# Two GNN layers on 64 small graphs: new orders of the steps on four engines, waits that follow the producer's order, and six stores

## The diff under test

All lists but that of the loads are new. Within them the pairs are no longer in sequence: PE makes `s3` for pairs 1, 0, 3, 2 and `x1` for 1, 0, 3, 2, for example, where it was 0, 1, 2, 3. So that a wait still means the right pair, a wait now counts turns in the list of the engine that produces (`turns_of`). `out` becomes one step for each graph, with a semaphore for each, and the stores become a list with six stores (two pairs and four graphs) where there were five (three pairs and two graphs). The operations themselves, their shapes and their number are the same. The diff, cut to its core; the other waits change in the way of those shown.

```diff
-STORE_ORDER = (0, 1, 2)
+STORE_ORDER = """
+pair:1 graph:4 graph:5 pair:0 graph:7 graph:6
+"""
 SP_ORDER = """
 x:0 x:1 first:0 weight:w1 adj:1 weight:w2 x:2 adj:2 weight:w3 x:3 adj:3 qk:0 qk:1 b3:0 weight:wv
 """
 PE_ORDER = """
-warm:13 zT:0/0 zT:1/1 o1:0/2 o1:1/3 s2:0/4 s2:1/5 o2:0/6 zT:2/7 o2:1/0 m:0/1 o1:2/2 zT:3/3 s3:0/4 s2:2/5 s3:1/6 x1:0/7
-o1:3/2 o2:2/0 m:1 x1:1/4 s2:3/3 s3:2/5 h2T:0/7 o2:3/6 x1:2/2 t:0/0 s3:3/1 h2T:1/4 agg:0/3 x1:3/5 agg:1/7 v:0/6 h2T:2/2
-t:1/1 t:2/4 h2T:3/5 turn_w:0/3 agg:2/0 v:1/7 agg:3/2 turn_p:0/1 t:3/3 v:2/0 v:3/5 turn_w:1/1 v:4/2 v:5/4 turn_p:1/6
-v:6/7 v:7/3
+warm:13 zT:0/0 zT:1/1 o1:0/2 o1:1/3 s2:0/4 zT:2/5 s2:1/6 o2:0/7 o2:1/0 zT:3/1 o1:2/2 o1:3/3 m:0/4 s3:1/5 s3:0/6 x1:1/1
+s2:3/7 m:1 o2:3/0 s2:2/2 x1:0/3 s3:3/5 o2:2/1 h2T:1/7 x1:3/6 agg:1/4 h2T:0/0 s3:2/3 t:1/2 x1:2/5 agg:0/1 h2T:3/6 t:0/7
+t:3/4 v:0/3 agg:3/0 h2T:2/5 agg:2/1 turn_w:0/6 t:2/7 v:1/2 v:3/0 turn_p:0/5 turn_w:1/1 v:2/6 v:4/4 turn_p:1/7 v:5/5
+v:7/0 v:6/1
 """
 ACT_ORDER = """
-h:0 h:1 zT_hi:0 zT_hi:1 o1:0 o1:1 s2:0 h:2 s2:1 zT_hi:2 o2:0 h:3 o1:2 o2:1 s3_hi:0 zT_hi:3 s3_hi:1 s2:2 o1:3 o2:2
-m_hi:0 h2:0 h2m_hi:0 s2:3 s3_hi:2 h2T_hi:0 o2:3 h2:1 h2m_hi:1 s3_hi:3 h2T_hi:1 h2:2 agg:0 h2m_hi:2 h2T_hi:2 agg:1 h2:3
-h2m_hi:3 exp:0 h2T_hi:3 agg:2 p_col:0 agg:3 scale_v:0 exp:1 p_col:1
+h:0 h:1 zT_hi:0 zT_hi:1 o1:0 o1:1 h:2 zT_hi:2 s2:0 s2:1 h:3 zT_hi:3 o2:0 o2:1 o1:2 o1:3 s3_hi:1 s3_hi:0 s2:3 m_hi:0
+o2:3 h2:1 h2m_hi:1 s2:2 s3_hi:3 o2:2 h2:0 h2T_hi:1 h2T_hi:0 h2m_hi:0 s3_hi:2 agg:1 h2:3 agg:0 h2T_hi:3 h2m_hi:3 h2:2
+h2m_hi:2 h2T_hi:2 agg:3 agg:2 exp:0 p_col:0 exp:1 scale_v:0 p_col:1
 """
 DVE_ORDER = """
-stats1:0 aggr1:0 stats1:1 shift1:0 aggr1:1 aT_hi:0 shift1:1 w_hi:w1 w_lo:w1 zT_lo:0 w_hi:w2 zT_lo:1 stats1:2 aT_hi:1
-o1_hi:0 o1_lo:0 aggr1:2 o1_hi:1 o1_lo:1 shift1:2 stats1:3 w_hi:w3 aT_hi:2 aggr1:3 shift1:3 zT_lo:2 w_hi:wv o2_hi:0
-o1_hi:2 o2_hi:1 o1_lo:2 s3_lo:0 zT_lo:3 x1:0 stats2:0 s3_lo:1 aT_hi:3 o1_hi:3 aggr2:0 o1_lo:3 o2_hi:2 shift2:0 m_lo:0
-x1:1 stats2:1 aggr2:1 h2m_lo:0 s3_lo:2 shift2:1 h2T_lo:0 o2_hi:3 x1:2 stats2:2 h2m_lo:1 aggr2:2 s3_lo:3 shift2:2
-h2T_lo:1 x1:3 stats2:3 aggr2:3 weigh:0 shift2:3 h2T_lo:2 weigh:1 h2m_lo:2 least:0 h2m_lo:3 p_row:0 h2T_lo:3 weigh:2
-weigh:3 least:1 p_row:1 out:1 out:2 out:3
+stats1:0 aggr1:0 stats1:1 aggr1:1 shift1:0 shift1:1 w_hi:w1 w_lo:w1 zT_lo:0 w_hi:w2 stats1:2 zT_lo:1 aggr1:2 aT_hi:2
+o1_hi:0 o1_lo:0 shift1:2 aT_hi:1 o1_hi:1 stats1:3 w_hi:w3 aggr1:3 o1_lo:1 aT_hi:3 aT_hi:0 zT_lo:2 shift1:3 zT_lo:3
+o2_hi:0 o2_hi:1 o1_hi:3 o1_lo:3 s3_lo:1 o1_hi:2 x1:1 o1_lo:2 stats2:1 s3_lo:0 aggr2:1 m_lo:0 w_hi:wv shift2:1 o2_hi:3
+x1:0 stats2:0 aggr2:0 s3_lo:3 shift2:0 h2m_lo:1 o2_hi:2 x1:3 stats2:3 h2T_lo:1 aggr2:3 h2m_lo:0 s3_lo:2 shift2:3
+h2T_lo:0 x1:2 stats2:2 aggr2:2 h2T_lo:3 shift2:2 h2m_lo:3 weigh:0 weigh:1 h2m_lo:2 h2T_lo:2 least:0 weigh:3 p_row:0
+weigh:2 least:1 out:3 p_row:1 out:2 out:4 out:5 out:7 out:6
 """
 POOL_ORDER = """
-pow1:0 pow1:1 w_lo:w2 pow1:2 pow1:3 w_lo:w3 aT_lo:0 o2_lo:0 minus_mask:0 add_b3:0 o2_lo:1 add_b3:1 w_lo:wv aT_lo:1
-aT_lo:2 pow2:0 o2_lo:2 add_b3:2 pow2:1 add_b3:3 aT_lo:3 o2_lo:3 pow2:2 pow2:3 add_v:0
+pow1:0 pow1:1 w_lo:w2 pow1:2 pow1:3 aT_lo:2 w_lo:w3 aT_lo:1 add_b3:1 add_b3:2 o2_lo:1 o2_lo:0 aT_lo:0 minus_mask:0
+add_b3:3 aT_lo:3 add_b3:0 pow2:1 o2_lo:3 w_lo:wv pow2:0 o2_lo:2 pow2:3 pow2:2 add_v:0
...
+def turns_of(order):
+
+    turns, seen = {}, {}
+    for name, at in steps_of(order):
+        seen[name] = seen.get(name, 0) + 1
+        turns[name, at] = seen[name]
+    return turns
...
+        on_pe, on_act, on_dve, on_pool = (turns_of(o) for o in (PE_ORDER, ACT_ORDER, DVE_ORDER, POOL_ORDER))
...
-        out_made = sem("out_made")
+        out_made = sems("out_made", range(GB * EARLY_PAIRS, B))
...
             def store_pair(p):
                 if p < EARLY_PAIRS:
-                    sp.wait_ge(early_out_made, p + 1)
+                    sp.wait_ge(early_out_made, on_pool["add_v", p])
                 else:
-                    sp.wait_ge(out_made, GB * (p - EARLY_PAIRS + 1))
+                    for g in range(GB):
+                        sp.wait_ge(out_made[GB * p + g], 1)
                 sp.dma_start(out[p], x_pair[p][:]).then_inc(out_stored, 16)
 
-            for p in STORE_ORDER:
-                store_pair(p)
-            for n in range(B - GB, B):
-                sp.wait_ge(out_made, n - GB * EARLY_PAIRS + 1)
-                sp.dma_start(out[PAIRS - 1][:, n % GB], x_pair[PAIRS - 1][:, n % GB]).then_inc(out_stored, 16)
-            sp.wait_ge(out_stored, 16 * (PAIRS - 1 + GB))
+            def store_graph(n):
+                p, g = divmod(n, GB)
+                sp.wait_ge(out_made[n], 1)
+                sp.dma_start(out[p][:, g], x_pair[p][:, g]).then_inc(out_stored, 16)
+
+            store = {"pair": store_pair, "graph": store_graph}
+            stores = list(steps_of(STORE_ORDER))
+            for what, at in stores:
+                store[what](at)
+            sp.wait_ge(out_stored, 16 * len(stores))
...
-                if p == 0:
+                if on_pool["add_b3", p] == 1:
                     pool.wait_ge(b3_loaded, 16)
-                pool.wait_ge(h_made, GB * (p + 1))
+                pool.wait_ge(h_made, GB * on_act["h", p])
...
-                act.wait_ge(agg_done, p + 1)
+                act.wait_ge(agg_done, on_pe["agg", p])
...
-                    dve.wait_ge(x1_made, p + 1)
+                    dve.wait_ge(x1_made, on_dve["x1", p])
...
-            def output(p):
-
+            def output(n):
+
+                p, g = divmod(n, GB)
                 q, first = place[p]
                 dve.wait_ge(p_col_made, q + 1)
-                for g in range(GB):
-                    dve.wait_ge(v_done, GB * p + g + 1)
-                    nc.vector.scalar_tensor_tensor(out=x_pair[p][:, g], in0=ps_v(GB * p + g), scalar=p_col[q][:, first + g:first + g + 1],
-                                                   in1=x_pair[p][:, g], op0=ALU.mult, op1=ALU.add).then_inc(out_made, 1)
+                dve.wait_ge(v_done, on_pe["v", n])
+                nc.vector.scalar_tensor_tensor(out=x_pair[p][:, g], in0=ps_v(n), scalar=p_col[q][:, first + g:first + g + 1],
+                                               in1=x_pair[p][:, g], op0=ALU.mult, op1=ALU.add).then_inc(out_made[n], 1)
...
-                    "agg": lambda p: (agg_made, p + 1), "turn_w": lambda q: (e_made, q + 1),
-                    "v": lambda n: (v_scaled, n // GB + 1) if n < GB * EARLY_PAIRS else (out_made, n + 1 - GB * EARLY_PAIRS),
...
-                    pe.wait_ge(h_made, GB * p + g + 1)
+                    pe.wait_ge(h_made, GB * (on_act["h", p] - 1) + g + 1)
...
-                pe.wait_ge(w_col_made, SOFTMAX[q][-1] + 1)
+                pe.wait_ge(w_col_made, max(on_dve["weigh", p] for p in SOFTMAX[q]))
```

More of the change, by code:

```diff
@@ L267, in power @@
             def power(layer, p):
-                pool.wait_ge(mv_made[layer], p + 1)
+                pool.wait_ge(mv_made[layer], on_dve[f"aggr{layer}", p])
                 pool.tensor_tensor(rstd[p][:], mv[p][:, :, 1], minus_half[:], ALU.pow).then_inc(rstd_made[layer], 1)
             def add_b3(p):
-                if p == 0:
+                if on_pool["add_b3", p] == 1:
                     pool.wait_ge(b3_loaded, 16)
-                pool.wait_ge(h_made, GB * (p + 1))
+                pool.wait_ge(h_made, GB * on_act["h", p])
                 pool.tensor_tensor(x_pair[p][:], x_pair[p][:], b3_all[:].unsqueeze(1).broadcast_to([P, GB, F]),
@@ L280, in aT_low @@
             def aT_low(p):
-                pool.wait_ge(aT_hi_made, p + 1)
+                pool.wait_ge(aT_hi_made, on_dve["aT_hi", p])
                 pool.tensor_tensor(aT_lo[p][:], aT[p][:], aT_hi[p][:].bitcast(F32), ALU.subtract).then_inc(aT_lo_made, 1)
             def o2_low(p):
-                pool.wait_ge(o2_hi_made, p + 1)
+                pool.wait_ge(o2_hi_made, on_dve["o2_hi", p])
                 pool.tensor_tensor(feat_lo[p][:], feat[p][:], feat_hi[p][:].bitcast(F32), ALU.subtract).then_inc(o2_lo_made, 1)
@@ L300, in normalize @@
             def normalize(layer, p, dst, made):
-                act.wait_ge(shift_made[layer], p + 1)
+                act.wait_ge(shift_made[layer], on_dve[f"shift{layer}", p])
                 for g in range(GB):
@@ L311, in zT_high @@
             def zT_high(p):
-                act.wait_ge(zT_done, p + 1)
+                act.wait_ge(zT_done, on_pe["zT", p])
                 nc.scalar.activation(feat_hi[p][:], by_chunk("zT", p), ACT.Copy).then_inc(zT_hi_made, 1)
             def o1_whole(p):
-                if p == 0:
+                if on_act["o1", p] == 1:
                     act.wait_ge(adj_loaded[0], 16)
-                act.wait_ge(o1_done, p + 1)
+                act.wait_ge(o1_done, on_pe["o1", p])
                 for c in range(C):
@@ L323, in s2_whole @@
             def s2_whole(p):
-                act.wait_ge(s2_done, p + 1)
+                act.wait_ge(s2_done, on_pe["s2", p])
```

(108 more changed lines are left out.)

## What the kernel has to compute

```python
def gcn(x, adj, W, b):                         # adj: (graphs, 128, 128)
    return einsum('bnm,bmh->bnh', adj, einsum('bnf,fh->bnh', x, W)) + b

h = maximum(layernorm(x), 0)
x = x + gcn(relu(gcn(relu(gcn(h, adj, W1, b1)), adj, W2, b2)), adj, W3, b3)
h = maximum(layernorm(x), 0)
q, k = split(h @ Wqk, 2, axis=-1); v = h @ Wv
w = mask * einsum('bid,bid->bi', q, adj @ (k * mask[:, :, None])) / sqrt(256)
x = x + softmax(w, axis=1)[:, :, None] * v
```

## The kernel as it stood

| what | value |
| --- | --- |
| time, median of 3 runs | 60.35 us (60.28 to 60.47) |
| span of the profiled execution, slowest core (core 5) | 58.7 us (all cores 57.9 to 58.7) |
| PE busy | 53.1 us, 90% of the span |
| DVE, ACT, POOL busy | 41.9, 32.7, 25.7 us |
| granted TensorE clock, mean of core 5 | 0.994 |
| PE busy in the stretch 36 to 42 us | 6.00 of 6.00 us |
| PE busy in the stretch 30 to 36 us | 5.24 of 6.00 us |

### One profiled run, no edit

One profiled execution on the slowest core, in us unless ns is written; L12 is line 12 of the kernel. 1 busy time (PEld: TensorE's weight loads), 2 busy tenths in 40 slices (PEclk: granted clock), 3 DMA queues, 4 the chain that ended last, 5 costly groups with the idle time before them and its releaser, 6 DMA issues.

```text
span 58.7 us, 1121 instructions; the slowest of 8 cores (57.9 to 58.7 us)
## 1 busy us (share of the span) xinstructions
PE 53.1 (90%) x393; PEld 47.6 (81%) x393; DVE 41.9 (71%) x123; ACT 32.7 (56%) x70; POOL 25.7 (44%) x32
## 2 busy tenths in 40 slices
PE   1999959999999999999999949999999999999900
PEld 0333549989999999999999939989999998998800
DVE  2047467989948329916998999996999989266930
ACT  5300893363929584515690998947899766604000
POOL 4004402606098585999769849764022000350000
PEclk9999999999999999999999999999999999999997
DMA  0889999984100000000000000000000000004193
GB/s 0 205 221 139 266 315 329 264 294 165 40 0 11 0 0 0 0 6 0 0 0 11 0 0 6 0 0 0 0 0 0 0 11 0 0 0 179 74 356 106
DMA packets 2885, 4.40 MB, mean 75 GB/s; under 512 B 320, under 2 KB 1216, under 8 KB 2880
## 3 DMA queue, kind: packets, MB, share of 16 engines
q1 hardware_dynamic: 2880, 4.33, 25.4%
HBM read 3.28 MB, written 1.05 MB: 74 GB/s over the span
## 4 chain that ended last, share of the span: by engine, by line
PE 64%; DMA 10%; DVE 8%; ACT 7%; SPq 3%; issue 2%; POOL 2%; DVEq 0%
PE psum L530 49%; DMA aT<-in_adjT 10%; PE psum L561 5%; PE psum L608 5%; DVE x_pair L494 4%; PE psum L639 2%; DVE shift L419 2%; ACT h L304 2%; POOL rstd L270 2%; ACT node_hi L341 2%; PE psum L550 1%; ACT feat L320 1%; SPq L212 1%; ACT s L325 1%; ACT e_row L355 1%
## 5 line engine op out<-in xcount | busy, mean ns | idle before, releaser
L270 POOL TENSOR_TENSOR rstd<-mv,minus_half 128x2 f32<-128x2 f32 x8 | 6.3, 792 | 14.1 <-DVE mv L413 14.1
L304 ACT ACTIVATE h<-x_pair,shift,rstd 128x256 f32<-128x256 f32 x16 | 8.8, 599 | 6.0 <-DVE shift L419 5.9
L404 DVE BATCH_NORM_STATS2 stats<-x_pair 128x6 f32<-128x256 f32 x16 | 6.0, 414 | 2.7 <-DMA x_pair<-in_x 2.5
L542 PE MATMUL psum<-zeros 128*128 128x512 bf16 x13 | 5.7, 632 | 1.2 <-DVE zeros L380 1.2
L286 POOL TENSOR_TENSOR feat_lo<-feat,feat_hi 128x512 fp32r<-128x512 f32 x4 | 5.6, 1389 | 2.0 <-DVE feat_hi L440 2.0
L530 PE MATMUL psum<-w_hi,feat_hi 128*128 128x256 f32 x32 | 5.4, 290 | 0.1
L320 ACT ACTIVATE feat<-psum,first 128x256 f32<-128x256 f32 x8 | 3.4, 473 | 3.4 <-PE psum L530 3.4
L530 PE MATMUL psum<-w_hi,feat_lo 128*128 128x256 f32 x32 | 5.2, 286 | 0.0
L277 POOL TENSOR_TENSOR x_pair<-x_pair,b_all 128x512 f32<-128x512 f32 x4 | 5.2, 1294 | 0.1
L542 PEld LDWEIGHTS psum<-zeros 128*128 128x128 bf16 x13 | 1.8, 145 | 4.2 <-issue 3.0
L530 PE MATMUL psum<-w_lo,feat_hi 128*128 128x256 f32 x32 | 5.1, 282 | 0.0
(11 more groups left out here) (83 smaller groups left out, 144.1 us busy)
## 6 DMA issues: line engine op xcount, KB each, us to landing
x_pair<-in_x SPq DMA_DIRECT2D x4, 256.0 KB, 4.7
w_raw<-in_w SPq DMA_DIRECT2D x3, 256.0 KB, 6.0
out<-x_pair SPq DMA_DIRECT2D x3, 256.0 KB, 2.1
qk<-in_qkT SPq DMA_DIRECT2D x2, 256.0 KB, 8.1
aT<-in_adjT SPq DMA_DIRECT2D x3, 128.0 KB, 6.6
wv_raw<-in_wv SPq DMA_DIRECT2D x1, 256.0 KB, 7.8
out<-x_pair SPq DMA_DIRECT2D x2, 128.0 KB, 2.1
first<-in_first SPq DMA_DIRECT2D x1, 134.0 KB, 4.9
```

Source lines behind the costliest of these rows:

```text
L270: pool.tensor_tensor(rstd[p][:], mv[p][:, :, 1], minus_half[:], ALU.pow).then_inc(rstd_made[layer], 1)
L304: nc.scalar.activation(dst[p][:, g], x_pair[p][:, g], ACT.Relu, bias=shift[p][:, g:g + 1], scale=rstd[p][:, g:g + 1]).then_inc(made, 1)
L404: last = nc.vector.bn_stats(stats[p][:, g, 0:6], x_pair[p][:, g, :])
L542: nc.tensor.matmul(psum[:, BANKS - 1, :], zeros[:, 0:P], zeros[:], start=True, stop=True)
```

## Expected

The prediction took PE (TensorE) to bound the kernel and summed -0.8 (hole before `o2:3`) + 0.3 (`zT:3`) + 0.25 (last store) = -0.25 us, which makes 60.1 us, with a range of 59.4 to 60.9.

## Timing with the edit

The edit saved 1.6% of the run time.

The changed kernel took 59.59 us (median of 4 runs, 59.16 to 59.59), beside 60.32 us (60.28 to 60.47) for the kernel before: ratio 0.9841, 95% interval 0.9806 to 0.9875, so 0.96 us faster by the ratio (0.75 to 1.17 us). The forecast was 0.25 us faster, so the change brought nearly four times as much. The granted TensorE clock of the profiled executions was 0.992 to 1.000 before and 0.990 to 1.000 after, so the difference doesn't come from the clock.

The account below looks back on a forecast made before the run.

Parts of the forecast that it names:

- PE bounds the kernel: From the product awaiting the second adjacency load to the last of v, PE hardly stops; only holes and ends can move.
- the hole in front of `o2:3` closes: On PE, the 0.8 us wait of `o2:3` for `s2:3` should vanish in the new order: -0.8 us.
- ScalarE takes `s2:3` at once: ScalarE evacuates `s2:3` without making `h2:0` and `h2m_hi:0` first, while PE makes `m:1`; so the 0.8 us wait closes.
- `zT:3` waits 0.3 us for `h:3` (+0.3): On PE, `zT:3` comes before `m:0`; second graph of `h:3` ready near 19.2, wanted near 18.9: +0.3 us, an estimate.
- the store of pair 0 pushes the last store back (+0.25): At the tail, pair 0's store comes between those of graphs 5 and 7, delaying the last by about half an issue: +0.25 us.
- the two added terms: Costs set against the gain: +0.3 us for `zT:3` waiting on `h:3`, +0.25 us for pair 0's store at the tail.
- The rival: In-order engines meet new late inputs; two holes of the old size, old one closed, make 61.2 us; slower had chance 0.33.

## Looking back

### Why the prediction named the right hole and sized the change too small

The main cause of the measured 0.96 us (0.75 to 1.17 us): TensorE (PE) no longer stands idle where the product `o2:3` waited 0.76 us for ScalarE to evacuate `s2:3`. From the first product of `o1:0` to the last of `v`, PE took 46.44 us before and 45.43 us after (means of 8 cores), and the start and the tail moved by 0.13 and 0.05 us. That hole went back to one small instruction: VectorE's `shift2:0`, the shift that the second layer norm of pair 0 (`h2:0`) waits for. It takes 0.16 us as a rule and took 1.24 us, as it began 0.06 us after a large subtraction on GpSimd and ended with it. With nothing changed in the kernel before but one wait, by which GpSimd starts that subtraction only once `shift2:0` is made, the kernel took 59.85 us beside 60.59, ratio 0.9876 (0.9836 to 0.9916), and the stretch of PE fell by 0.76 us. That is three quarters of what the whole change brought there. The new orders take the hold away without a wait: VectorE makes the shift of pair 1, the first pair now, ahead of the copy `o2_hi:3` that GpSimd's next subtraction needs, so GpSimd has nothing to start with until the shift is made, and it took 0.16 us. They also give the layer norm more room on TensorE: from the first `x1` product to the transpose of the same pair it is 8.7 us where it was 7.5, so `h2` of that pair is ready 2.5 us before its transpose starts, where it was 0.1. That taking the hold away closes the hole by itself was run; that the added room alone would is only argued. The remaining 0.25 us of the stretch was not taken apart by a run; in the kernel with the added wait a later shift still took 0.92 us beside a GpSimd addition, and the product `t:0` behind it took 0.22 us more than before.

Point by point, the prediction:

- That PE bounds the kernel, and that with the same products only its holes and the two ends can move, was right. The start and the tail did not move by more than 0.13 us.
- That the hole in front of `o2:3` closes, for -0.8, was right, and its size nearly so. It was worth somewhat more than the 0.76 us of recorded idle time: `o2:3` started 1.35 us after the transpose in front of it (mean of 8 cores), where elsewhere the next product starts 0.44 us after such a transpose or sooner, so 0.90 us too much. The record of that transpose lasts 0.60 us, so records of products overlap by some 0.16 us, and idle time leaves this out.
- That it closes because ScalarE takes `s2:3` at once was only half of it. In the new list the place of that step is needed: with `s2:3` one step later there, `o2:3` waited 1.2 us. But it is not enough. With that step alone moved ahead in the kernel before, the kernel took 60.57 us beside 60.50 (ratio 0.9999, 0.9971 to 1.0028), and with `o2:3` moved ahead on PE as well the ratio was 1.0034 (0.9989 to 1.0079): the hole went on to `x1:2`. With three engines' orders fitted to what PE wants, and the slow shift left, the ratio was 1.0026 (0.9994 to 1.0058), and the hole came up at `t:0`. ScalarE had stood idle for 1.56 us before `h2:0`; what was late was its input. The prediction did not ask why ScalarE was late, and that the hole would not come back further on was not worked out in it, so that its -0.8 came so near was in part luck.
- That `zT:3` waits 0.3 us for `h:3` (+0.3) failed, and is a good part of the wrong size. The term took the end of the shift for `h:3` from the trace before, where this shift took 1.21 us beside a GpSimd subtraction. In the new orders this shift took 0.35 us, `h:3` was ready at 18.34, and `zT:3` started at 18.41 without idle time.
- That the store of pair 0 pushes the last store back (+0.25) failed too. The prediction gave no time at which that store is ready in the new order. Five products of `v` follow the turn of the second softmax's scores, where it was four, so its `exp` comes one product earlier against the end; and though ScalarE now scales pair 0 only behind it, the addition for pair 0 was done 1.6 us before the last out step ended, and the last issue began just where that step ended. With five stores instead of six, and that of pair 0 not among the last ones, the tail behind PE's last product was 2.87 us, as with six.

Without the two added terms the sum is -0.8, inside the interval of 0.75 to 1.17 us. The error in size is thus in what the change was thought to add: the first term was priced with a ready time that the change itself altered, the second with a queue that did not form. The rival, new late inputs that make two new holes and 61.2 us, did not come: behind the first product of `o1:0`, PE had no idle time on 7 of 8 cores and 0.3 us on one.

That PE's holes count nearly in full was shown from the other side. With two steps swapped on ScalarE in the changed kernel, so that `o2:3` waited 1.2 us, the stretch of PE rose by 1.00 us and the kernel took 60.63 us, as long as before the change (ratio to it 1.0024, 0.9994 to 1.0055).

What holds the small instruction is told by the rows thus: it starts while a large GpSimd instruction runs and ends with it (1.24, 1.21 and 0.79 us in the kernel before; 0.92 us in the kernel with the added wait), and `shift2:0` took 0.16 us when GpSimd was made to start after it. The Trainium skill, page "SBUF — State Buffer", section "Who interferes with whom", says that a VectorE instruction with two inputs in SBUF contends with a GpSimd instruction that reads SBUF; the same page's section "Summary: rules for kernel authors" says that the second of the two to issue fully blocks until the first finishes. By that rule the shift, whose two inputs are in SBUF, waits for the rest of GpSimd's 1.28 us, and the trace agrees: it starts 0.06 us behind and takes 1.24 us. The same page of the Trainium skill says that a VectorE instruction with at most one SBUF input, outside the modes that use both port pairs, doesn't contend with GpSimd. The trace agrees here too: `x1:1`, an addition that reads PSUM and one SBUF tile, began 0.58 us behind GpSimd's 1.30 us addition (32.78 and 32.20 us in the kernel before) and took 0.67 us, as it took 0.69 us for pair 3, at 41.85 us, with GpSimd idle.

### What to carry to other kernels

- When an engine reports a hole, follow its input back for three links before moving steps: here the last link was an evacuation behind other work, and moving it alone only moved the hole; three links back stood a 0.16 us instruction that took 1.24 us.
- Compare least, median and most of a small instruction's durations. Where the most is many times the median, look at which large GpSimd instruction began just before, and order the copy that feeds it behind the small one, or let GpSimd wait: here one wait was worth 0.75 us of 60.6.
- Before a wait is priced for a new order, ask whether the ready time used comes from a stretch that the change itself alters.

### What the runs showed of the hardware that I had not expected

A VectorE instruction on 128x2 elements took 1.24 us, eight times its 0.16, when it started 0.06 us behind a 128x512 subtraction of GpSimd, and ended within 0.02 us of it; it is cheap to be first and dear to be second by 0.06 us. The other way round, GpSimd's 128x2 power took 1.06 us instead of 0.71 where it began 0.17 us after VectorE's 0.65 us subtraction of two SBUF tiles (at 29.93 us in the kernel before).
